# Layer norms split into moments, Newton steps and application in a fused Mamba, attention and mixture-of-experts kernel

**Trace summary.** How to read it: one execution, slowest core, us unless ns; L and a number is a source line. 1 busy time by engine, 2 the same in 40 slices (tenths; PEclk the granted TensorE clock), 3 DMA queues, 4 the chain that set the end, 5 groups by cost and what they waited for, 6 DMA issues and landing times. The chain is left out here.

```text
span 412.8 us, 6127 instructions; the slowest of 8 cores (406.6 to 412.8 us)
## 1 busy us (share of the span) xinstructions
PE 343.1 (83%) x2012; PEld 254.5 (62%) x2012; DVE 292.5 (71%) x721; ACT 237.8 (58%) x482; POOL 178.3 (43%) x145
## 2 busy tenths in 40 slices
PE   8988888988989867684998698688886987699995
PEld 6765445544745433244998697355554656699994
DVE  7587999699859999937756665644467583867652
ACT  1489865686568546204479465446586576445552
POOL 1067796559547966003358476112000000334563
PEclk9998888878876877777999899555579689989999
DMA  7201021001010200003000000000000000000000
GB/s 157 84 0 39 0 76 40 1 0 47 32 39 0 77 0 2 0 0 96 2 2 0 0 2 1 2 0 2 1 2 0 2 1 4 1 2 1 14 2 13
DMA packets 4305, 7.64 MB, mean 18 GB/s; under 512 B 425, under 2 KB 2089, under 8 KB 4274
## 3 DMA queue, kind: packets, MB, share of 16 engines
q1 hardware_dynamic: 4274, 7.25, 6.6%
HBM read 6.99 MB, written 0.26 MB: 18 GB/s over the span
## 5 line engine op out<-in xcount | busy, mean ns | idle before, releaser
L957 POOL TENSOR_TENSOR hidden_lo<-hidden,hidden_hi 128x512 fp32r<-128x512 f32 x44 | 57.0, 1298 | 139.8 <-ACT hidden_hi L936 139.8
L662 POOL TENSOR_TENSOR drive_then_state<-dtu,b_rows 128x1024 f32<-128x1024 f32 x31 | 73.1, 2362 | 55.4 <-ACT b_rows L625 54.4
L671 DVE TENSOR_TENSOR_SCAN drive_then_state<-bank,drive_then_state 128x256 f32<-128x256 f32 x128 | 82.4, 701 | 12.3 <-ACT bank L635 12.3
L615 PE MATMUL bank<-state_c,ident 128*128 128x512 f32 x128 | 80.5, 760 | 0.0
L635 ACT ACTIVATE bank<-dt,a_neg 128x256 f32<-128x256 f32 x128 | 55.3, 466 | 22.3 <-DVE drive_then_state L671 21.8
L592 PE MATMUL bank<-bc_split,row_select 128*128 128x256 f32 x128 | 44.6, 446 | 17.7 <-DVE state_c L680 16.4
L948 DVE TENSOR_TENSOR silu_gate<-silu_gate,bank 128x512 f32<-128x512 f32 x44 | 30.1, 685 | 34.3 <-ACT silu_gate L931 34.3
L874 PE MATMUL bank<-ffn_xT_hi,ffn_w_hi 128*128 128x256 f32 x176 | 52.5, 298 | 0.0
L936 ACT ACTIVATE hidden_hi<-hidden 128x512 fp32r<-128x512 f32 x44 | 27.8, 631 | 41.0 <-PE bank L893 35.8
L875 PE MATMUL bank<-ffn_xT_hi,ffn_w_lo 128*128 128x256 f32 x176 | 51.2, 291 | 0.0
L876 PE MATMUL bank<-ffn_xT_lo,ffn_w_hi 128*128 128x256 f32 x176 | 51.1, 291 | 0.0
(11 more groups left out here) (214 smaller groups left out, 629.8 us busy)
## 6 DMA issues: line engine op xcount, KB each, us to landing
ffn_w_raw<-in_wffn SPq DMA_DIRECT2D x11, 384.0 KB, 3.3
w_in<-in_win SPq DMA_DIRECT2D x2, 256.0 KB, 6.1
probs<-in_wqk SPq DMA_DIRECT2D x1, 512.0 KB, 3.8
row_params<-in_rows SPq DMA_DIRECT2D x1, 396.0 KB
stream<-in_x SPq DMA_DIRECT2D x2, 128.0 KB, 3.9
w_out<-in_wout SPq DMA_DIRECT2D x1, 256.0 KB
probs<-in_rel SPq DMA_DIRECT2D x1, 256.0 KB, 3.9
out_x<-stream SPq DMA_DIRECT2D x2, 128.0 KB, 1.8
```

Source lines behind the costliest of these rows:

```text
L615: m = e.matmul(Y[:], ident[:], hc[:, g % 2, i, :], start=(j == 0 and i == 0), stop=(j == PAIRS - 1 and i == 1))
L662: e.tensor_tensor(pair[:, :, :, 1:], over_n, over_h, ALU.mult).then_inc(drive_done, 1)
L671: m = e.tensor_tensor_scan(row[:, 1:], DECAY[i][:, hh * C:(hh + 1) * C], row[:, 1:], start, ALU.mult, ALU.add)
L957: e.tensor_tensor(hl[:, g % 2, :], hf[:, g % 3, :], f32(hh_[:, g % 2, :]), ALU.subtract).then_inc(lo_done, 1)
```

**Starting point.**

| | us |
|---|---|
| median of 3 runs (lowest to highest) | 414.74 (413.46 to 421.49) |
| profiled execution, its own time | 414.59 |
| span of its slowest core (of all cores) | 412.8 (406.6 to 412.8) |
| TensorE busy | 343.1 (83%) |
| VectorE busy | 292.5 (71%) |
| ScalarE busy | 237.8 (58%) |
| GpSimd busy | 178.3 (43%) |

**Computes.**

```python
def _mamba(x):                        # two layers
    for l in range(2):
        residual = x
        h = _mamba_layer(x, ...)      # in_proj, conv, selective scan over 16 states, gate, out_proj
        x = _layer_norm(h, ln_w[l], ln_b[l]) + residual      # the output norm
    return x

x = x + _mamba(_layernorm(x))
x = x + _ffn(_layernorm(x))           # logits, top 2, silu(x Wg) * (x Wu), Wd, combine
x = x + _attn(_layernorm(x))          # kqv, scores + alibi, softmax, values, projection
x = x + _ffn(_layernorm(x))
# _layernorm(x) = (x - mean) / sqrt(var + eps)
```

**Change tried.** The magic-number guess moves from `finish` into `moments`, and one Newton step becomes a function, so that steps of other work can stand between the parts of a norm. A kind of call named "pool" runs its Newton steps on GpSimd, with four plain instructions in place of three. The last Mamba unit's output norm and two others (attention chunk 1, second FFN chunk 0) become "pool"; the other two spread their Newton steps on VectorE over the gaps of FFN steps. The jobs that hang on the norms move to later places. The last `dve_yg`, `pe_out`, `dve_post_moments` and `dve_post` leave their place ahead of the FFN and enter its steps; the last `act_post_guess` goes. The first scores of attention go ahead of the FFN's last down product. In `dve_post_moments` the centred values stay in PSUM.

```diff
     def moments(self, e, call, src):
...
+        if self.calls[call] != "act":
+            self.magic_guess(e, call)          # 3 instructions, formerly in finish
...
+    def newton_step(self, e, call, step):
+        y, half = self.homes[call][:, 0:SC], self.homes[call][:, SC:2 * SC]
+        new = y if step < self.NEWTON - 1 else self.r[:]
+        if self.calls[call] == "pool":
+            at = self.base(call) + 2 * SC + 3 + 4 * step
             e.wait_ge(self.done, at)
+            e.tensor_tensor(self.hy[:], half, y, ALU.mult).then_inc(self.done, 1)
             e.wait_ge(self.done, at + 1)
+            e.tensor_tensor(self.h2[:], self.hy[:], y, ALU.mult).then_inc(self.done, 1)
             e.wait_ge(self.done, at + 2)
+            e.tensor_scalar(self.h2[:], self.h2[:], -1.5, None, ALU.add).then_inc(self.done, 1)
+            e.wait_ge(self.done, at + 3)
+            e.tensor_tensor(new, self.h2[:], y, ALU.mult).then_inc(self.done, 1)
+            return
+        at = self.base(call) + 2 * SC + 3 + 3 * step
...
-        ffn_ln = LayerNorm("ffn_ln", sb, sem, ("act",) + ("newton",) * 3, ...)
+        ffn_ln = LayerNorm("ffn_ln", sb, sem, ("act", "newton", "pool", "newton"), ...)
-            ln_out = LayerNorm("ln_out", sbm, sem, ("act",) * UNITS, ...)
+            ln_out = LayerNorm("ln_out", sbm, sem, ("act",) * (UNITS - 1) + ("pool",), ...)
-            att_ln = LayerNorm("att_ln", sba, sem, ("newton",) * CH, ...)
+            att_ln = LayerNorm("att_ln", sba, sem, ("newton", "pool"), ...)
...
     "pe": {
-        ("f", 0): ((2, "pe_fx", 1), (3, "pe_logits", 1), (5, "pe_ct", 1),),
+        ("f", 0): ((0, "pe_out", 3), (5, "pe_fx", 1), (6, "pe_logits", 1), (9, "pe_ct", 1),),
-        ("a", 0): ((0, "pe_v", 0), (1, "pe_yt", 1), (6, "pe_ax", 1), (8, "pe_qk", 1, 0), ...
+        ("a", 0): ((0, "pe_qk", 0, 6), (0, "pe_qk", 0, 7), (0, "pe_v", 0), (1, "pe_yt", 1), (7, "pe_ax", 1), ...
...
     "dve": {
-        ("f", 0): ((0.5, "dve_ffn_moments", 1), (0.5, "dve_ffn_finish", 1), (2, "dve_fx", 1),
-                   (3, "dve_route_a", 1), (3.5, "dve_route_b", 1), (8, "dve_cc", 1),),
-        ("f", 1): ((2, "dve_ffn_add", 0), (2, "dve_att_norm", 0), (3, "dve_ax", 0), (7, "dve_qk", 0, 0), ...
+        ("f", 0): ((-0.5, "dve_yg", 3), (0.5, "dve_post_moments", 3), (3, "dve_post", 3), (3, "dve_ffn_moments", 1),
+                   (3.5, "dve_ffn_rstd", 1, 0), (4, "dve_ffn_rstd", 1, 1), (4.5, "dve_ffn_rstd", 1, 2), (4.5, "dve_ffn_apply", 1),
+                   (5.5, "dve_fx", 1), (6.5, "dve_route_a", 1), (7.5, "dve_route_b", 1), (9.5, "dve_cc", 1),),
+        ("f", 1): ((3, "dve_ffn_add", 0), (3, "dve_att_moments", 0), (3.5, "dve_att_rstd", 0, 0), (4, "dve_att_rstd", 0, 1),
+                   (4.5, "dve_att_rstd", 0, 2), (4.5, "dve_att_apply", 0), (5.5, "dve_ax", 0), (7, "dve_qk", 0, 0), ...
-                   (6, "dve_att_norm", 1), (7, "dve_ax", 1), (11, "dve_qk", 1, 0), ...
+                   (6, "dve_att_moments", 1), (8, "dve_ax", 1), (11, "dve_qk", 1, 0), ...
...
     "pool": {
-        ("f", 0): ((0, "pool_v_zero"), (9, "pool_att_weights"), (10, "pool_mask", 0, 4), ...
+        ("f", 0): ((0, "pool_post_rstd", 0), (1, "pool_post_rstd", 1), (1, "pool_post_rstd", 2), (8, "pool_att_weights"), ...
-        ("a", 0): ((0, "pool_qk", 0, 6), (4, "pool_qk", 0, 7), (5, "pool_bp", 0),),
+        ("a", 0): ((0, "pool_qk", 0, 6), (0, "pool_qk", 0, 7), (6, "pool_att_rstd", 1), (6, "pool_att_apply", 1), (6, "pool_bp", 1),),
...
+                   (28, "pool_qk", 1, 7), (29, "pool_ffn_rstd", 2), (29, "pool_ffn_apply", 2),),
...
         def attention_pe(e, h):
-            pe_scores(e, 0)
...
             pe_nsum(e, LAST_G)
-            pe_out(e, UNITS - 1)
...
                 for g in range(end - LAG, end):
+                    if ffn == 0 and g == end - 1:
+                        pe_scores(e, 0)
                     pe_down(e, g)
...
-            act_post_guess(e, UNITS - 1)
...
             dve_cmul(e, LAST_G)
-            dve_yg(e, UNITS - 1)
-            dve_post_moments(e, UNITS - 1)
-            dve_post(e, UNITS - 1)
```

More of the change, by code:

```diff
@@ L121, in steps @@
     def steps(self, call):
-        return 2 * SC + (3 if self.calls[call] == "act" else 3 + 3 * self.NEWTON)
+        return 2 * SC + {"act": 3, "newton": 3 + 3 * self.NEWTON, "pool": 3 + 4 * self.NEWTON}[self.calls[call]]
     def base(self, call):
@@ L146, in moments, with magic_guess @@
         e.wait_ge(self.done, base + 2 * SC)
+        if self.calls[call] != "act":
+            self.magic_guess(e, call)
+    def magic_guess(self, e, call):
+        n, y, half = self.base(call) + 2 * SC, self.homes[call][:, 0:SC], self.homes[call][:, SC:2 * SC]
+        e.wait_ge(self.done, n)
+        e.tensor_scalar(half, self.mv[:, :, 1], EPS, 0.5, ALU.add, ALU.mult).then_inc(self.done, 1)
+        e.wait_ge(self.done, n + 1)
+        e.tensor_scalar(self.h2[:].bitcast(I32), half.bitcast(I32), 1, None, ALU.logical_shift_right).then_inc(self.done, 1)
+        e.wait_ge(self.done, n + 2)
+        e.tensor_scalar(y.bitcast(I32), self.h2[:].bitcast(I32), -1, self.GUESS, ALU.mult, ALU.add).then_inc(self.done, 1)
     def act_guess(self, e, call):
@@ L157, in finish @@
         n = self.base(call) + 2 * SC
-        y, half = self.homes[call][:, 0:SC], self.homes[call][:, SC:2 * SC]
+        y = self.homes[call][:, 0:SC]
         var = self.mv[:, :, 1]
@@ L166, in finish @@
             e.wait_ge(self.done, n + 2)
-            e.scalar_tensor_tensor(self.r[:], self.h2[:], 1.5, y, ALU.add, ALU.mult).then_inc(self.done, 1)
+            e.scalar_tensor_tensor(y if self.applies else self.r[:], self.h2[:], 1.5, y, ALU.add, ALU.mult).then_inc(self.done, 1)
             return
[L169 to L172, removed]
@@ L173, in finish @@
-        e.wait_ge(self.done, n + 2)
-        e.tensor_scalar(y.bitcast(I32), half.bitcast(I32), -1, self.GUESS, ALU.mult, ALU.add).then_inc(self.done, 1)
-        for step in range(self.NEWTON):
-            at = n + 3 + 3 * step
+        for step in range(self.NEWTON):
+            self.newton_step(e, call, step)
+    def newton_step(self, e, call, step):
[3 more added lines that the diff above has]
+            at = self.base(call) + 2 * SC + 3 + 4 * step
@@ new lines, in newton_step @@
+            e.wait_ge(self.done, at + 3)
+            e.tensor_tensor(new, self.h2[:], y, ALU.mult).then_inc(self.done, 1)
+            return
+        at = self.base(call) + 2 * SC + 3 + 3 * step
+        e.wait_ge(self.done, at)
+        e.scalar_tensor_tensor(self.hy[:], self.mv[:, :, 1], EPS, y, ALU.add, ALU.mult).then_inc(self.done, 1)
+        e.wait_ge(self.done, at + 1)
+        e.scalar_tensor_tensor(self.h2[:], self.hy[:], 0.5, y, ALU.mult, ALU.mult).then_inc(self.done, 1)
+        e.wait_ge(self.done, at + 2)
@@ L184, in apply @@
+        e.scalar_tensor_tensor(new, self.h2[:], 1.5, y, ALU.subtract, ALU.mult).then_inc(self.done, 1)
     def apply(self, e, call, src, dst):
@@ L186, in apply @@
         for s in range(SC):
-            e.tensor_scalar(dst(s), src(s), self.mean(s), self.rstd(s), ALU.subtract, ALU.mult).then_inc(self.done, 1)
+            if self.calls[call] == "act":
+                root = self.homes[call][:, s:s + 1].to_broadcast([P, D])
+                e.scalar_tensor_tensor(dst(s), src(s), self.mean(s), root, ALU.subtract, ALU.mult).then_inc(self.done, 1)
+            else:
+                e.tensor_scalar(dst(s), src(s), self.mean(s), self.rstd(s), ALU.subtract, ALU.mult).then_inc(self.done, 1)
 PLACES = {
@@ L200 @@
         ("m", 3): ((0.5, "pe_out", 2), (2.5, "pe_fx", 0), (3.5, "pe_logits", 0), (5.5, "pe_ct", 0),),
-        ("f", 0): ((2, "pe_fx", 1), (3, "pe_logits", 1), (5, "pe_ct", 1),),
[L202 to L205, removed]
+        ("f", 0): ((0, "pe_out", 3), (5, "pe_fx", 1), (6, "pe_logits", 1), (9, "pe_ct", 1),),
+        ("f", 1): ((3, "pe_yt", 0), (5, "pe_ax", 0), (6, "pe_qk", 0, 0), (7, "pe_qk", 0, 1), (8, "pe_qk", 0, 2),
+                   (8, "pe_qk", 0, 3), (9, "pe_qk", 0, 4), (10, "pe_qk", 0, 5),),
+        ("a", 0): ((0, "pe_qk", 0, 6), (0, "pe_qk", 0, 7), (0, "pe_v", 0), (1, "pe_yt", 1), (7, "pe_ax", 1), (8, "pe_qk", 1, 0),
+                   (10, "pe_qk", 1, 1),
                    (12, "pe_qk", 1, 2), (13, "pe_qk", 1, 3), (14, "pe_yq", 0), (17, "pe_qk", 1, 4),
@@ L224 @@
                    (3.5, "act_split", 10), (5.25, "act_route", 0), (6.25, "act_cc", 0),),
[L225 to L231, removed]
+        ("f", 0): ((5, "act_fx", 1), (7, "act_route", 1), (7, "act_att_weights"), (8, "act_bias", 0, 2), (9, "act_cc", 1),
+                   (9, "act_bias", 2, 2), (10, "act_bias", 4, 2),),
+        ("f", 1): ((0, "act_bias", 6, 2), (1, "act_bias", 8, 2), (2, "act_out", 0), (2, "act_bias", 10, 2),
+                   (3, "act_bias", 12, 2), (4, "act_bias", 14, 2), (5, "act_ax", 0),
+                   (6, "act_qk", 0, 0), (7, "act_qk", 0, 1), (8, "act_qk", 0, 2), (8, "act_qk", 0, 3),
```

(53 more changed lines are left out.)

26 lines of the change are left out of this document (11 added, 15 removed).

**After the run.** Change in run time: -3.7%.

| | before | after |
|---|---|---|
| median, us (lowest to highest, 10 runs each) | 414.16 (412.48 to 421.49) | 400.33 (396.95 to 410.93) |
| ratio of the times, 95% interval | | 0.9634 (0.9599 to 0.9669) |
| profiled execution, its own time | 414.59 | 397.07 |
| its span, median of the 8 cores | 407.1 | 393.4 |
| slowest core | 412.8 | 395.3 |

The change is 13.8 us faster by the medians. On the chip's two dies some executions run in a slower state; the ratio leaves them out.

What follows compares the result with a forecast made beforehand. TensorE was taken to bound the kernel, waiting on VectorE's norms. About 4.5 us at the first FFN, some 3 us at other norms and perhaps 2 us at attention's second norm gave about 9.5: 414.7 - 9.5 = 405 us, range 397 to 413.

Steps and rivals of the forecast that it cites:

- norms that stand in one piece on VectorE: Where norms stand, TensorE cannot write the next routing weights until VectorE reads the last: waits of 10.0 us in 7 pieces.
- some 3 us: Gain expected from the other waits on VectorE's norms, attention's first and the second FFN's, the rest of the 10.0 us.
- half of 2.9 us: First FFN's second product: 2.9 us beyond a settled step, half given back because moments, application and routing stay on VectorE.
- The entry into the first FFN: At Mamba's end, the FFN's matmuls start 1.9 us earlier and VectorE's first product about 3 us earlier.
- 4.5 us for entry and first chunk together: At the first FFN: first product about 3 us earlier, plus half of the 2.9 us before the next product.
- Attention's second norm: TensorE's 3.4 us wait there becomes perhaps 2 us shorter; it still waits for GpSimd, but VectorE's maxima go on.
- The strongest case against: At attention's start, later GpSimd instructions keep TensorE at half clock some 20 us more, ending at 417 us; over 2% slower 0.05.

**Why the prediction was right, and where its terms missed.**

The forecast was 405 us, 9.5 us of gain, all from VectorE no longer standing inside a norm while TensorE waits. The time is 400.33 us, 13.8 us less. Direction, range and main mechanism hold; four of its terms were off. It is partly luck that the total came so close: the forecast had neither the 3.6 us that Mamba gained nor the 2.9 us that attention lost, and these two nearly cancel.

**The main cause: norms that stand in one piece on VectorE.** TensorE writes each FFN step's routing weights into one bank that VectorE must have read, so a long block on VectorE stops TensorE. With only the three spread norms gathered into one piece again, the changed kernel lost 2.4, 3.4 and 3.4 us in the three FFN chunks that hold one (9.2 us in all), took 0.9861 of the old kernel's time where the change takes 0.9634, and TensorE's waits for VectorE's product went from 3.8 back to 10.7 us. The forecast named this cause and its waits, but sized it too low for the two later norms, attention's first and the second FFN's last: it gave them "some 3 us" and another 2 us that it put elsewhere, and they measured 3.4 us each, 6.8 together. At the first FFN it gave half of 2.9 us back to work left on VectorE. There work did come back: the chunk as a whole became only 0.4 us shorter, as the spread norm's 2.4 us were nearly used up by the output norm that moved into its steps (1.9 us).

**The entry into the first FFN.** Forecast: the first matmul 1.9 us and VectorE's first product 3 us earlier. Measured from Mamba's last state product, between cores of equal granted clock, the first product came 4.5 us earlier (by the medians 5.2, of which 0.7 is clock). With the old entry put back into the changed kernel these 4.5 us were lost, yet the chunk that followed was 1.9 us shorter at equal clock, because the output norm was no longer in its steps. So 2.6 us last, and 1.3 us on the cores where that chunk ran at a higher clock. The forecast's 4.5 us for entry and first chunk together stand against 4.9 at equal clock (40.2 to 35.3 us from Mamba's last state product to the chunk's eleventh product). That is close because two errors offset each other: the entry was sized 1.5 us too low and the chunk's own gain 1 us too high.

**Mamba: a term that was missing.** The forecast had no gain before Mamba's end; it counted only waits of TensorE in the stages behind. In Mamba VectorE was the busier of the two (130.2 of 147 us on core 0, TensorE 122.4). Mamba became 3.6 us shorter, through two edits that look like housekeeping: the centred values of the output norm stay in PSUM, and the factor of the first FFN's norm is read from PSUM, by an instruction of another form (this edit is not among the lines of the diff that are shown). In the old trace the pair that applied that norm took 2.15 us and ended within 0.1 us of GpSimd's instruction in flight; in the new one it takes 0.61 with GpSimd's instruction starting inside it. These edits alone, put into the old kernel, took 0.9858 of its time (0.9768 to 0.9948) and 2.9 us off Mamba. Of the 3.5 us by which VectorE's busy time in Mamba fell, 1.4 us is a small subtraction that no edit touches and that no longer meets GpSimd.

That the place of the operands matters is shown where the form stayed the same: the output norm's last pair of products, started 0.1 us behind the same GpSimd subtraction, took 0.61 us with one operand in PSUM and 1.63 us with that operand moved to SBUF. With the new instructions kept and the operands in SBUF, the FFN norm's guess with them, Mamba was 4.7 us longer. For the pair that applies the FFN norm, place and form were not told apart. The Trainium skill, "SBUF — State Buffer", section "Who interferes with whom", says that a VectorE instruction with two SBUF inputs contends with a GpSimd instruction that reads SBUF and that one with at most one such input, outside the two-port modes, does not; the traces agree: two products on two values per row took 0.87 and 1.73 us with both inputs in SBUF, 0.13 and 0.16 with one in PSUM. The step that failed was to read the diff for where the work moves and not for where its operands lie.

**Attention's second norm: a row put in the wrong place.** The forecast took a 3.4 us wait of TensorE for a normed tile to be attention's second norm and expected 2 us from it. By its time, 231 us, it was the first norm, inside the first FFN; there the wait fell to 0.7 us, part of the 3.4 us that this chunk gained. At the second norm TensorE had waited 2.2 us for VectorE's maxima, and now waits 3.0 us for GpSimd, whose Newton steps and application are slower than VectorE's (3.3 and 1.59 us against 1.7 and 0.60). Nothing was gained there. With this norm back on VectorE the kernel took 398.04 us, which cannot be told from the change.

**The strongest case against.** It said that a slower GpSimd and a longer stay at the half clock could cost some 10 us beyond all gains and end at 417 us; its own figures, 10 us on top of 405, give 415. A little of it came: attention grew from 92.0 to 94.9 us. But GpSimd's norm alone does not do it. A kernel with the same attention, the norm on GpSimd and the same 3.0 us wait ran attention in 91.7 us, where the mean granted clock over attention was 0.82 to 0.85 on seven cores; in the change it was 0.75 to 0.78 on seven. With the norm on VectorE the clock was as low as in the change. Why the clock falls earlier in one than in the other was not settled.

**What to carry to other kernels.**

Where two engines hand a single buffer back and forth, look for the longest unbroken block on the side that is not the bottleneck: here a norm in one piece cost 2.4 to 3.4 us more than the same norm divided over steps that had room. When VectorE and GpSimd work side by side, read the diff for the memory in which operands lie; an instruction on two values per row that lasts over a microsecond and ends with GpSimd's was the sign here. And before a wait is given to a piece of work, find its start time: one line of code can stand in two places.

**What the runs showed of the hardware that was not expected.**

An instruction on two values per row can wait as long as a large one: a VectorE subtraction that no edit touched took 1.51 us in the kernel before, beside GpSimd's 2.35 us product, and 0.14 us in the changed kernel, where it fell between two of GpSimd's large instructions. So a small shift in time can show as a step of over 1 us far from an edit.

The granted clock went with differences of identical work as large as a real change: attention ran between 91.6 and 97.6 us on the eight cores of one execution of the kernel before, and the two slowest cores, at 97.6 and 96.3 us, were those whose clock stayed at 0.50, the lower level, over the third stretch of attention (30 to 50 us from its start), where the others had 0.91 to 1.00.
